# The transposed image of a per-channel circular convolution, laid out with its channels innermost

## The chip, the cores and the metric

The kernel runs on all 8 cores of one Trainium2 chip. The batch of 32 images is split evenly, 4 to a core, and the cores exchange nothing. The metric is the device time of one execution in microseconds (us), taken on the slowest core; the figure quoted for a kernel is the median of its runs.

## What is computed

Input `x` is 32 images of 96 channels by 56 x 56 pixels, in fp32. Two residual blocks follow each other:

```python
x = x + _L0_conv_ref(_gn(x), weight, bias, meta_pe)
x = x + _L1_conv_ref(_gn(x), qkv_w, proj_w, ..., fc1_w, fc1_b, fc2_w, fc2_b)

def _L0_conv_ref(x, weight, bias, meta_pe):      # weight (96, 1, 56, 1)
    x = x + meta_pe
    x_cat = jnp.concatenate([x, x[:, :, :-1, :]], axis=2)
    out = jax.lax.conv_general_dilated(x_cat, weight, ..., feature_group_count=dim)
    return out + bias[None, :, None, None]
```

`_gn` is a group norm over 32 groups of 3 channels. The first block is a circular convolution along the height: for each channel a 56 x 56 circulant matrix applied to every column of the image. The second block is linear attention over the 3136 pixels of an image (8 heads of 12) plus a feed-forward net with 384 hidden units; it is not touched by the change and matters only as what follows.

## The kernel before

**Layout.** The four images live in SBUF as `x1`, 96 channels on the partitions and 3136 pixels along each. The second block walks them in 28 tiles of 448 pixels, one slot of a software pipeline per tile; the first block (lines 600 to 640 on TensorE) is the subject here.

**The convolution.** The circulant product contracts over the height, so the height has to be on the partitions. It goes in three steps.

1. *Forward transposes* (`conv_fwd`, line 607). A quad is 8 neighbouring image columns. `scale_quad` (ScalarE, line 1202) with `add_position` (GpSimd, line 1371), or `normalise_quad` (VectorE, line 948) alone, writes the normalised quad with the position term into a ring `xg` (it lies in the tile `first`, by which name the profile calls it); both read `x1` column by column, so with a step of 56 elements. TensorE transposes it in 4 pieces of two columns each: out come 120 partitions (56 heights of one column at 0 to 55, 56 of the other at 64 to 119) by 4 x 96 channels in a PSUM bank. `quad_out` (ScalarE, line 1173) copies these 384 elements a partition into `xt`. There are 7 quads an image, 28 in all.
2. *Products* (`conv`, line 628). Two images form a group, 56 column pairs. One part handles 8 channels: for each channel `c` and each half of the partitions one fp32 product, with the circulant `circ[:, c, :]` (in the tile `shared`) as the stationary operand, 56 x 56, and the channel's 56 columns of `xt` as the moving one. That is 16 products a part, each in two records, so 32 records a part; 12 parts a group, 24 in all. `conv_out` (ScalarE, line 1181) copies the part's 448 elements a partition back to the place in `xt` that they came from.
3. *Back transposes* (`conv_back`, line 640). For each quad 4 transposes with `xt` as the stationary operand: 96 channels of one column pair, 120 partitions; the moving operand is the identity. `conv_add` (VectorE, line 953) adds the result and the bias to `x1`, reading PSUM with a step of 64 elements and `x1` in runs of 8.

**The tile of the change** is `xt`, 120 partitions by 96 channels by 112 column pairs. In the kernel before the column pairs are innermost:

```python
xt = sb("xt", [CTOK, C, B * WP])
```

So line 1173 writes with a step of 112 elements, line 628 reads its moving columns side by side, line 1181 writes them side by side, and line 640 reads its stationary columns with a step of 112 elements.

**What sets the order.** `OPENING` (line 187 on) is one hand-made list of steps which all engines walk, each doing its own share of a step: the stages of images 0 and 1, the 12 parts of group 0 with the work of images 2 and 3 threaded between them (`BETWEEN`, line 169), then the back transposes of image 0 alternating with 8 parts of group 1. The last 4 parts and the other back transposes are placed at gaps of the slots of the main loop (`PARTS`, `at`). Ahead of many steps a `keep` entry has TensorE multiply an all-zero bf16 tile, `idle`, into the bank `p_ch` (line 555, 128 x 512 each); of these products nothing is used. In the main loop there are two such ahead of each part.

**Banks.** In the opening the steps of TensorE go round three PSUM banks, `p_conv`, `p_hid1` and `p_hid0` (the profile calls the last two `p_hid`); `bank_for` makes a step wait until the last user of its bank has been copied out. In the main loop they have `p_conv` alone. Before the back transposes of a group, TensorE waits for the `conv_out` of the group's last part; before its first product, for the `quad_out` of all its quads.

Of the kernel before, what the change touches and what calls it, by code (L numbers as in the profile page):

```python
# [39 lines left out]
IMAGES, C, S = 32, 96, 56  # L40
B = IMAGES // CORES
# [10 lines left out]
CH = 4  # L52
# [3 lines left out]
WP = S // PAIR  # L56
# [9 lines left out]
CTOK = SECOND + S  # L66
# [171 lines left out]
def build(nc, x, circ_d, pe_d, consts, qkv_w, proj_w, vecs_d, fc1_w, fc1_b, fc2_w, out):  # L238
# [3 lines left out]
    with ExitStack() as ctx:  # L242
        def sb(name, shape, dt=F32):
            return ctx.enter_context(nc.sbuf_tensor(name, shape, dt))
# [4 lines left out]
        def sem(name):  # L249
            return ctx.enter_context(nc.semaphore(name))  # L250
# [3 lines left out]
        ident = const[:, K_ID:K_ID + 128]  # L254
# [5 lines left out]
        circ = shared[0:CTOK, VQ_RING + 2 * O_RING - circ_rows:].rearrange("p r f -> p (r f)")[:, 0:C * S].rearrange("p (c h) -> p c h", c=C)  # L260
# [17 lines left out]
        xg = first[0:C, 0:XG_RING * quad_cols].rearrange("p (n k r h) -> p n k r h", k=CH, r=PAIR, h=SECOND)  # L278
        sqr = first[0:TOK, 0:k_cols].rearrange("p (k c) -> p k c", k=CH)
        kv = first[0:TOK, k_cols:3 * k_cols].rearrange("p (n k c) -> p n k c", n=2, k=CH)  # L280
        xt = sb("xt", [CTOK, C, B * WP])


        xs = sb("xs", [C, 2, TILE])
# [57 lines left out]
        s_conv, s_conv_out, s_back, s_back_out = sem("s_conv"), sem("s_conv_out"), sem("s_back"), sem("s_back_out")  # L342
# [58 lines left out]
        def chunks(ap):  # L401
            return ap.rearrange("p (k f) -> p k f", k=CH)
# [15 lines left out]
        def xt_quad(i, q):  # L418
            w = WP * i + CH * q
            return slice(w, w + CH)  # L420


        def quad_count(i, q):
            return QUADS * i + q + 1
# [17 lines left out]
        def part_count(g, p):  # L442
            return CONV_PARTS * g + p + 1
# [43 lines left out]
        def is_early(step):  # L487
            return step in OPENING

        bank_of, last_in_bank = {}, {}  # L490
# [60 lines left out]
        def _(pe):  # L551
            def keep_clock(dst, count):

                for _ in range(count):
                    pe.matmul(dst[:], idle[:, 0:128], idle[:], start=True, stop=True)  # L555
# [27 lines left out]
            def bank_for(step):  # L583

                if last_in_bank[step] is not None:
                    pe.wait_ge(*emptied(last_in_bank[step]))
                return bank_of[step]
# [22 lines left out]
            def conv(g, p):  # L610

                dst = bank_for(("conv", g, p))
                if p == 0:
                    for i in CONV_GROUPS[g]:
                        pe.wait_ge(s_fwd_out, quad_count(i, QUADS - 1))
                    if g == 0:
                        for r in range(len(COLUMNS)):
                            pe.wait_ge(s_circ[r], 16)
                w = WP * CONV_GROUPS[g][0]
                N, n_ch = WP * len(CONV_GROUPS[g]), CONV_CH  # L620
                if not is_early(("conv", g, p)):
                    keep_clock(dst, KEEP_LATE)

                pe.matmul(dst[0:C, 0:1], ident[0:C, 0:C], ident[0:C, 0:1], start=True, stop=True)
                for k in range(n_ch):
                    c = n_ch * p + k
                    for r in COLUMNS:
                        mm = pe.matmul(dst[r:r + S, N * k:N * k + N], circ[r:r + S, c, :], xt[r:r + S, c, w:w + N],  # L628
                                       start=True, stop=True)
                mm.then_inc(s_conv, 1)  # L630

            def conv_back(i, q):

                dst = bank_for(("back", i, q))
                if q == 0:
                    g = next(g for g, images in enumerate(CONV_GROUPS) if i in images)
                    pe.wait_ge(s_conv_out, part_count(g, CONV_PARTS - 1))
                for k in range(CH):
                    t = PAIR * SECOND * k
                    mm = pe.transpose(dst[0:C, t:t + CTOK], xt[:, :, WP * i + CH * q + k], ident[0:CTOK, 0:CTOK])  # L640
                mm.then_inc(s_back, 1)

            def conv_step(step):
                if step[0] in PE_STEPS:
                    PE_STEPS[step[0]](*step[1:])

            PE_STEPS = dict(setup=setup, mean=gn_mean, var=gn_var, fwd=conv_fwd, conv=conv, back=conv_back)

            def to_tokens(n):
# [517 lines left out]
        def _(act):  # L1167
# [2 lines left out]

            def quad_out(i, q):
                act.wait_ge(s_fwd, quad_count(i, q))
                nc.scalar.copy(xt[:, :, xt_quad(i, q)].rearrange("p c k -> p k c"),
                               chunks(bank_of["fwd", i, q][0:CTOK, 0:CH * C])).then_inc(s_fwd_out, 1)

            def conv_out(g, p):

                act.wait_ge(s_conv, part_count(g, p))
                w = WP * CONV_GROUPS[g][0]
                N, n_ch = WP * len(CONV_GROUPS[g]), CONV_CH  # L1180
                nc.scalar.copy(xt[:, n_ch * p:n_ch * (p + 1), w:w + N],
                               bank_of["conv", g, p][0:CTOK, 0:n_ch * N].rearrange("p (c n) -> p c n", c=n_ch)).then_inc(s_conv_out, 1)

            def setup(phase):

# [11 lines left out]
            def scale_quad(i, q):  # L1197

                if not on_vector(i, q):
# [3 lines left out]
                                         scale=gn_a["in"][:, i, :]).then_inc(s_scaled, 1)  # L1203

            ACT_STEPS = dict(setup=setup, scale=scale_quad, fwd=quad_out, conv=conv_out)

            def conv_step(step):
# [307 lines left out]
```

## Time and profile before

| | us |
|---|---|
| median of 3 runs | 443.33 |
| lowest, highest | 442.96, 445.83 |
| the profiled execution's own time | 445.87 |
| its span, first to last instruction, slowest core | 444.1 |
| spans of the 8 cores | 438.4 to 444.1 |

Over the span TensorE's matmuls are busy for 376.8 us (85%), VectorE for 357.5 (81%), ScalarE for 267.3 (60%), GpSimd for 244.1 (55%). PE stands for TensorE's matmuls, PEld for its weight loads, DVE for VectorE, ACT for ScalarE, POOL for GpSimd; L628 is line 628. Matmuls are pipelined, and a record's duration holds the way through the array, so the work of a series is told by the distance of its starts rather than by the duration of one. "PEclk" is the share of full speed that TensorE's clock was granted. The convolution's work ends, apart from late back transposes, about 102 us into the span.

### The profile page before, as it was taken

What the parts mean: (1) busy time and instruction counts of PE and PEld (TensorE: products, weight loads), DVE (VectorE), ACT (ScalarE), POOL (GpSimd) and SP (SyncE); (2) the same over time, 40 slices, a digit from 0 to 9 for tenths busy, and PEclk for the clock granted to TensorE, in tenths of its full rate; (3) what the DMA queues carried; (4) which work ended last, traced back from release to release, by engine and by line L of the source; (5) the groups of instructions that cost most, each with busy time, mean ns of one, the idle gap of its engine ahead of it and who ended that gap; (6) DMA issues with size and microseconds to landing.
All of it is one profiled execution on the core that took longest, in us unless ns stands there. A gap on an engine that the chain in (4) does not pass through costs nothing.

```text
span 444.1 us, 8603 instructions; the slowest of 8 cores (438.4 to 444.1 us)
## 1 busy us (share of the span) xinstructions
PE 376.8 (85%) x2881; PEld 303.8 (68%) x2881; DVE 357.5 (81%) x917; ACT 267.3 (60%) x607; POOL 244.1 (55%) x330
## 2 busy tenths in 40 slices
PE   7579989989769777976989898989898888888896
PEld 2456778778667666866767776777677677776752
DVE  6376676459788887776798999999979989999896
ACT  1477485368446555545767777777666677775542
POOL 0243130036564755355577777777777777777723
PEclk9676999999678787667998999999989999999999
DMA  8994000000000000000000000030000002000006
GB/s 207 210 192 105 3 4 1 3 1 1 1 1 1 1 1 0 1 0 1 1 1 1 1 1 1 0 110 1 1 1 2 1 17 93 2 1 1 1 1 217
DMA packets 3335, 13.26 MB, mean 30 GB/s; under 512 B 1228, under 2 KB 2316, under 8 KB 2604
## 3 DMA queue, kind: packets, MB, share of 16 engines
q1 hardware_dynamic: 3292, 12.72, 11.6%
q8 instruction: 23, 0.38, 0.4%
q14 instruction: 20, 0.16, 0.1%
HBM read 7.91 MB, written 4.82 MB: 29 GB/s over the span
## 4 chain that ended last, share of the span: by engine, by line
PE 51%; issue 15%; DVE 15%; ACT 9%; POOL 5%; DMA 2%; SPq 1%; POOLq 0%; ACTq 0%; DVEq 0%
PE p_out L674 5%; DVE y L1020 5%; PE p_out L675 4%; PE p_out L676 4%; PE p_tok L660 3%; PE p_ch L555 3%; PE p_qkv L674 3%; PE p_qkv L675 3%; PE p_hid L628 3%; PE p_qkv L676 3%; PE p_hid L674 3%; PE p_hid L676 3%; PE p_hid L675 3%; DMA b<-in_fc_b 2%; PE p_out L721 2%
## 5 line engine op out<-in xcount | busy, mean ns | idle before, releaser
L1244 ACT ACTIVATE first<-p_qkv 112x192 f32<-112x192 f32 x112 | 36.7, 328 | 69.5 <-PE p_qkv L676 67.6
L1385 POOL TENSOR_TENSOR ln_r<-ln_ve,pool_k 112x4 f32<-112x4 f32 x28 | 28.2, 1008 | 69.7 <-DVE ln_ve L983 69.7
L449 POOL TENSOR_TENSOR hid_lo<-hid,hid_hi 128x448 fp32r<-128x448 f32 x55 | 63.5, 1171 | 0.6 <-ACT hid_hi L1258 0.5
L1258 ACT CAST hid_hi<-hid 128x448 fp32r<-128x448 f32 x84 | 48.1, 574 | 25.8 <-PE p_out L676 24.9
L1251 ACT ACTIVATE hid<-p_hid,b 128x448 f32<-128x448 f32 x84 | 53.4, 636 | 11.6 <-PE p_hid L676 9.2
L1394 POOL TENSOR_TENSOR xn_lo<-xn,xn_hi 96x448 fp32r<-96x448 f32 x28 | 31.8, 1136 | 33.5 <-ACT xn_hi L1228 33.5
L674 PE MATMUL p_out<-hid_lo,w_2p_hi 128*96 128x448 f32 x84 | 37.3, 444 | 14.2 <-issue 14.2
L1020 DVE SCALAR_TENSOR_TENSOR y<-ss,seed 112x96 int32<-112x96 int32 (+1 forms) x31 | 44.4, 1434 | 0.7
L660 PE MATMUL p_tok<-const,xs 96*112 96x96 f32 x112 | 16.7, 280 | 29.1 <-DVE a_acc L1047 23.2
L660 PEld LDWEIGHTS p_tok<-const,xs 96*112 96x112 f32 x112 | 11.6, 150 | 42.5 <-issue 42.4
L674 PE MATMUL p_qkv<-w_qkv_lo,xn_hi 96*112 96x288 f32 x112 | 39.3, 351 | 0.4 <-POOL xn_lo L1394 0.4
L1025 DVE TENSOR_TENSOR y_t<-y 112x96 f32<-112x96 f32 (+1 forms) x62 | 36.8, 593 | 0.2
L675 PE MATMUL p_qkv<-w_qkv_hi,xn_hi 96*112 96x288 f32 x112 | 36.3, 324 | 0.0
L676 PE MATMUL p_qkv<-w_qkv_hi,xn_lo 96*112 96x288 f32 x112 | 35.9, 321 | 0.0
L999 DVE TENSOR_REDUCE ss<-first 112x32 f32<-112x384 f32 x56 | 30.7, 548 | 6.4 <-ACT first L1245 6.4
L1245 ACT COPY first<-p_qkv 112x192 f32<-112x192 f32 x112 | 35.5, 317 | 0.0
L675 PE MATMUL p_out<-hid_hi,w_2p_hi 128*96 128x448 f32 x84 | 35.1, 418 | 0.0
L674 PE MATMUL p_hid<-xn_lo,w_hi 96*128 96x448 f32 x84 | 35.0, 417 | 0.0
L676 PE MATMUL p_out<-hid_hi,w_2p_lo 128*96 128x448 f32 x84 | 34.9, 415 | 0.0
L675 PE MATMUL p_hid<-xn_hi,w_hi 96*128 96x448 f32 x84 | 32.3, 384 | 0.0
L676 PE MATMUL p_hid<-xn_hi,w_lo 96*128 96x448 f32 x84 | 32.3, 384 | 0.0
L555 PE MATMUL p_ch<-idle 128*128 128x512 bf16 x89 | 30.9, 460 | 1.2 <-DVE idle L870 1.2
(171 smaller groups left out, 1057.1 us busy)
## 6 DMA issues: line engine op xcount, KB each, us to landing
x<-in_x SPq DMA_DIRECT2D x3, 1176.0 KB, 20.4
out<-x SPq DMA_DIRECT2D x3, 1176.0 KB, 6.3
shared<-in_circ SPq DMA_DIRECT2D x2, 1176.0 KB
out<-x SPq DMA_DIRECT2D x7, 168.0 KB, 2.9
x<-in_x SPq DMA_DIRECT2D x3, 336.0 KB, 4.6
hid<-in_fc_w SPq DMA_DIRECT2D x2, 144.0 KB, 5.4
const<-in_consts SPq DMA_DIRECT2D x1, 208.0 KB, 4.6
x<-in_x SPq DMA_DIRECT2D x1, 168.0 KB, 6.5
```

The lines of the kernel that those rows point to most:

```text
L449: ops.tensor_tensor(hid_lo[:, m], hid[:, m], hid_hi[:, m].bitcast(F32), ALU.subtract).then_inc(s_hid_lo[m], 1)
L555: pe.matmul(dst[:], idle[:, 0:128], idle[:], start=True, stop=True)
L660: mm = pe.transpose(p_tok[0:TOK, C * k:C * k + C], xs[:, n % 2, TOK * k:TOK * k + TOK], ident[0:C, 0:C])
L674: pe.matmul(dst, l_hi, r_lo, start=first, stop=False)
L675: pe.matmul(dst, l_hi, r_hi, start=False, stop=False)
L676: return pe.matmul(dst, l_lo, r_hi, start=False, stop=last)
L1020: dve.scalar_tensor_tensor(out=yr.bitcast(I32), in0=part.bitcast(I32), scalar=-0.5, in1=seed[:, used], op0=ALU.mult, op1=ALU.add).then_inc ...
L1025: dve.tensor_tensor(y_t[:, used], yr, yr, ALU.mult).then_inc(s_newton, 1)
L1244: nc.scalar.activation(sqr[:, k, :], src[0:TOK, 0:2 * C], ACT.Square, scale=ROOT_SCALE)
L1245: nc.scalar.copy(kv[:, n % 2, k, :], src[0:TOK, C:3 * C]).then_inc(s_kv, 1)
L1251: nc.scalar.activation(hid[:, m], p_hid[(HM * n + m) % 2][:, 0:TILE], ACT.Silu, bias=b_1[:, m:m + 1]).then_inc(s_silu, 1)
L1258: nc.scalar.copy(hid_hi[:, m], hid[:, m]).then_inc(s_hid_hi, 1)
```

## The change

`xt` becomes 120 partitions by 112 column pairs by 96 channels, and the four places that use it follow. Line numbers stay as they are, and on each engine the same instructions stand in the same order; only their access patterns differ.

```diff
-        xt = sb("xt", [CTOK, C, B * WP])
+        xt = sb("xt", [CTOK, B * WP, C])
@@ conv (TensorE, line 628)
-                        mm = pe.matmul(dst[r:r + S, N * k:N * k + N], circ[r:r + S, c, :], xt[r:r + S, c, w:w + N],
+                        mm = pe.matmul(dst[r:r + S, N * k:N * k + N], circ[r:r + S, c, :], xt[r:r + S, w:w + N, c],
                                        start=True, stop=True)
@@ conv_back (TensorE, line 640)
-                    mm = pe.transpose(dst[0:C, t:t + CTOK], xt[:, :, WP * i + CH * q + k], ident[0:CTOK, 0:CTOK])
+                    mm = pe.transpose(dst[0:C, t:t + CTOK], xt[:, WP * i + CH * q + k, :], ident[0:CTOK, 0:CTOK])
@@ quad_out (ScalarE, line 1173)
-                nc.scalar.copy(xt[:, :, xt_quad(i, q)].rearrange("p c k -> p k c"),
+                nc.scalar.copy(xt[:, xt_quad(i, q), :],
                                chunks(bank_of["fwd", i, q][0:CTOK, 0:CH * C])).then_inc(s_fwd_out, 1)
@@ conv_out (ScalarE, line 1181)
-                nc.scalar.copy(xt[:, n_ch * p:n_ch * (p + 1), w:w + N],
-                               bank_of["conv", g, p][0:CTOK, 0:n_ch * N].rearrange("p (c n) -> p c n", c=n_ch)).then_inc(s_conv_out, 1)
+                nc.scalar.copy(xt[:, w:w + N, n_ch * p:n_ch * (p + 1)],
+                               bank_of["conv", g, p][0:CTOK, 0:n_ch * N].rearrange("p (c n) -> p n c", c=n_ch)).then_inc(s_conv_out, 1)
```

After it, line 1173 writes 384 elements side by side; line 628 reads its 56 moving columns with a step of 96 elements (384 bytes); line 1181 reads PSUM with a step of 56 elements and writes `xt` in runs of 8, a step of 96 between them; line 640 reads 96 stationary columns side by side.

## Rows read from the trace of the kernel before

**Rows 1.** Busy time by stretch (us): PE, PEld, DVE, ACT, POOL with instructions; PEclk, DMA share, GB/s.
```profile
18.60:41.20 22.60, 18.35 (x92) 12.29 (x90) 16.56 (x29) 18.17 (x22) 9.97 (x9) 0.65 0.86 175
41.20:52.40 11.20, 11.20 (x229) 9.05 (x228) 5.56 (x16) 5.02 (x9) 2.17 (x3) 0.99 0.02 5
52.40:58.90 6.50, 5.18 (x92) 4.21 (x91) 5.16 (x8) 4.60 (x7) 2.79 (x3) 1.00 0.00 0
58.90:68.40 9.50, 9.43 (x173) 7.88 (x172) 7.16 (x8) 7.29 (x11) 1.35 (x1) 1.00 0.02 4
68.40:72.40 4.00, 3.69 (x32) 2.88 (x32) 1.37 (x4) 3.24 (x5) 0.00 (x0) 1.00 0.00 0
72.40:86.60 14.20, 14.18 (x304) 12.04 (x303) 8.10 (x18) 4.92 (x9) 0.55 (x1) 1.00 0.01 2
```

**Rows 2.** The chain of waits in order of time: start us, us, what.
```profile
34.17 1.49 ACT xt L1173 x2
35.65 1.02 ACT first L1202
...
41.45 0.97 PE p_conv L628 x32
...
55.19 1.21 ACT first L1202
...
92.56 0.54 ACT xt L1181
...
96.09 0.99 PE p_conv L628 x32
97.10 0.54 ACT xt L1181
```

**Rows 3.** ScalarE's copies and VectorE's like operations: count | busy us, mean ns | idle before.
```profile
L1173 ACT COPY xt<-p_hid 120x384 f32<-120x384 f32 x19 | 15.4, 823 | 4.4 <-PE p_hid L607 4.2
L1188 ACT COPY hid<-p_qkv 96x384 f32<-96x384 f32 x1 | 0.5, 475 | 15.4 <-PE p_qkv L572 15.4
L1202 ACT ACTIVATE first<-x,gn_b_in,gn_a_in 96x448 f32<-96x448 f32 x10 | 12.1, 1219 | 0.0
L1219 ACT ACTIVATE xs<-x,gn_b_mid,gn_a_mid 96x448 f32<-96x448 f32 x8 | 6.1, 766 | 0.0
L948 DVE SCALAR_TENSOR_TENSOR first<-x,gn_a_in,pe_s 96x448 f32<-96x448 f32 x18 | 19.4, 1108 | 3.5 <-PE p_hid L607 3.4
L1066 DVE SCALAR_TENSOR_TENSOR x<-p_out,b,x 96x448 f32<-96x448 f32 x5 | 3.4, 677 | 5.4 <-PE p_out L676 5.4
L953 DVE SCALAR_TENSOR_TENSOR x<-p_conv,vecs,x 96x448 f32<-96x448 f32 x11 | 7.4, 675 | 7.6 <-PE p_conv L640 7.6
```

**Rows 4.** Timeline around the end of the first group's products: start us, us, engine, line.
```profile
68.42 0.53 ACT L1181 COPY xt<-p_hid 120x448 f32<-120x448 f32 x1 [0.55 <-PE p_hid L628]
68.89 0.81 ACT L1173 COPY xt<-p_hid 120x384 f32<-120x384 f32 x1
69.76 0.55 PE L607 MATMUL p_hid<-const,first 96*120 96x96 f32 x4 [0.20 <-ACT xt L1173]
70.16 1.49 ACT L1173 COPY xt<-p_hid 120x384 f32<-120x384 f32 x2
70.41 0.65 PE L640 MATMUL p_conv<-const,xt 120*96 120x120 f32 x4
71.06 1.20 PE L640 MATMUL p_hid<-const,xt 120*96 120x120 f32 x7
```

**Rows 5.** Weight loads of lines 640 and 669: count, duration ns min/median/max, first and last start us.
```profile
L640 PEld LDWEIGHTS p_conv<-const,xt x92: 158/160/203, 70.4 to 303.7; 120*96 120x96 f32 x92
L669 PEld LDWEIGHTS p_ch<-const,xn_t x112: 123/125/132, 90.3 to 400.5; 112*96 112x96 f32 x112
```

**Rows 6.** The first products of one part, at the full clock: start us, us, count.
```profile
72.38 0.31 PE L628 MATMUL p_conv<-xt,shared 56*56 56x56 f32 x4
72.38 0.36 PE L628 MATMUL p_conv<-xt,shared 56*56 56x56 f32 x6
```

## The prediction

> **What bounds the kernel now.** I read the busy time by stretch first, to see in which stage of the convolution which engine is full; then the chain of waits, to see on which of the four changed lines it really stands; then the groups of instructions by shape, to price accesses with a step; and last single records, where a median says too little.
>
> The stretches [rows 1] show TensorE full from 41.2 to 52.4 us (11.20 of 11.20), from 58.9 to 68.4 (9.43 of 9.50) and from 72.4 to 86.6 (14.18 of 14.20). These are the stretches with the circulant products. ScalarE has room there: 5.02 of 11.20, 7.29 of 9.50, 4.92 of 14.20. In the other three stretches (18.6 to 41.2, 52.4 to 58.9, 68.4 to 72.4) TensorE waits now and then, and ScalarE is busy for 18.17 of 22.60, 4.60 of 6.50 and 3.24 of 4.00. The chain says the same: 20 of the 24 parts of line 628 are on it, the first at 41.45 and the last at 96.09, 0.97 to 0.99 us each [rows 2], while the copies of line 1173 are on it only in the waiting stretches. So what happens to the products counts nearly in full, and what happens to ScalarE's copies counts only at the seams.
>
> **Line 1173, `quad_out`, 28 copies.** The copy with a step of 112 elements takes 823 ns for 384 elements; a copy of 384 elements from PSUM, side by side, takes 475, lines 1173 and 1188 [rows 3]. Each copy thus loses 0.35 us, 9.7 us of ScalarE's time in all. Where does it show?
> - 18.6 to 41.2. The chain holds a pair of copies at 34.17 (1.49 us) and behind it the scaling at 35.65 [rows 2]. The second copy of the pair waits for its own transposes as well, so I count one copy's gain less a little overlap of neighbours: 0.25 us. From there to 41.2 TensorE leads.
> - 52.4 to 58.9. The scaling at 55.19 [rows 2] stands in ScalarE's queue right behind one copy of line 1173: 0.25 to 0.35, and I take 0.3.
> - 68.4 to 72.4. Here `quad_out` sets the pace [rows 4]. The last `conv_out` starts at 68.42, the first of four `quad_out` at 68.89, and the last two stand at 70.16 for 1.49. The fourth group of forward transposes (69.76) waits for the first copy (68.89 + 0.81 = 69.70), and the three groups of back transposes (70.41, then two from 71.06 on, about 0.65 apart) each wait for one of the later copies. The distance of two copies is 0.47 behind the contiguous one of 448 elements, which takes 0.53, so neighbours overlap by 0.06; with 0.475 a copy the four would stand 0.41 apart: 68.89, 69.30, 69.71, 70.12, the last ending at 70.60. The third group of back transposes can then start at about 70.66, where it now waits until the last copy ends at 70.16 + 1.49 = 71.65. Gain 1.0. What is late next: the copies are still level with TensorE there, so ScalarE and TensorE end together and nothing more comes of it.
> - In the three full stretches the gain is hidden behind TensorE: nothing.
>
> Sum for line 1173: 0.25 + 0.3 + 1.0 = 1.55 us.
>
> **Line 640, back transposes, 28 groups of four.** Loading 96 stationary columns takes 160 ns (median) with the step and 125 without it [rows 5]: 35 ns, or 0.37 ns a column, which is close to one clock at 2.4 GHz (0.42). Within a group the loads lie under the transposes before them, so only the first load is open: 28 x 0.035 = 1.0 us, if all groups were on the path. Those up to 102 us mostly are, the later ones about half the time; I take 0.6. Both ends: 0 and 1.0.
>
> **Line 1181, `conv_out`, 24 copies.** After the change it reads PSUM with a step of 56 elements and writes runs of 8. No ScalarE instruction of the trace does this; `conv_add` on VectorE (line 953) does nearly the same (448 elements, PSUM with a step of 64, SBUF in runs of 8) and takes 675 ns, against 677 for line 1066, which takes everything side by side [rows 3]. That is the nearest row: cost 0. The far end is what a step of 56 elements in an SBUF read costs ScalarE, 1219 - 766 = 453 ns for 448 elements, lines 1202 and 1219 [rows 3]; 0.45 more a copy. This copy is on the path three times: at 68.42 [rows 4], at 92.56 and at 97.10 [rows 2]. So 0 to 1.35 us, and I take 0. In the full stretches the cover is ScalarE's idle half.
>
> **Line 628, the products: the step in the moving columns.** This decides. 16 products in 32 records a part; records go in pairs (the two halves of the partitions), and two more records move the end of a series from 0.31 to 0.36 us [rows 6]: 0.05 us a pair for 56 columns. The clock is granted in full there (PEclk 1.00 in rows 1), which is 2.4 GHz; two clocks a column are 56 x 0.83 = 47 ns, so an fp32 record takes a column every two clocks. The trace shows no moving operand with a step. What it shows of steps:
> - ScalarE reading SBUF: (1219 - 766) / 448 = 1.01 ns more an element; VectorE reading SBUF, lines 948 and 1066: (1108 - 677) / 448 = 0.96; ScalarE writing: (823 - 475) / 384 = 0.91 [rows 3].
> - TensorE reading the stationary operand: 0.37 ns more [rows 5]; if a column side by side takes one clock, 0.42 ns, that makes 0.79.
>
> The last is the nearest: same engine, same memory, same tile. By it TensorE gets a column with a step every 0.79 ns, and the products ask for one every 0.83 ns. So if each moving column is fetched once and held for its two clocks, the step costs nothing; I take that. If the two clocks are two sweeps over the columns, each column is fetched twice, and a record takes four clocks a column: 47 ns more a pair. The far ends: below nothing is excluded (reading side by side cannot be the slower way for the moving operand), above stands 1.01 x 56 = 57 ns a pair, 0.9 us a part, 18 us on 20 parts.
>
> The Trainium skill, "Advanced Engine Details and Errata", section "Memory Cachelines", speaks against the change: SBUF has cachelines of 16 bytes, at least two hits on one are needed to hide the memory's latency, and a different cacheline at every access costs. A step of 96 elements would pay on every column. Rows 3 and 5 agree with it for ScalarE, VectorE and the stationary operand; whether a consumer of half the rate pays too, they don't show. By that rule at its plainest the result would be that of the first rival below.
>
> **Sum.** 1.55 + 0.6 + 0 + 0 = 2.15 us gained. Against the profiled execution, 445.87, that makes 443.7; its time is 2.5 above the median of the runs shown, 443.33, and no stage of the difference touches the change, so I forecast 443.3 - 2.15 = 441.2. A measurement of this kernel can tell about 1% (4.4 us) from no change, so this would read as the same.
>
> **Rivals.**
> - *The products pay for the step (slower).* One mechanism: each record of line 628 takes longer for its 56 columns, in a stage where TensorE is full. It decides as soon as a fetch with a step takes longer than the record's two clocks a column. For it: three of four kinds of access to SBUF pay about 1 ns an element, and 20 parts are on the chain. Against it: TensorE's own reads pay only 0.37. Price at two sweeps: 16 x 0.047 = 0.75 us a part, 20 x 0.75 = 15 us; less the 2.15 gained: 456.2. At 0.37 ns on top of every column: 16 x 56 x 0.37 = 0.33 us a part, 6.6 in all, 447.8; at 0.9 a part 459.
> - *`conv_out` pays for the step in PSUM.* For it: ScalarE pays for steps in SBUF both ways. Against it: line 953. Price 1.35: 442.5.
> - *The change doesn't speed `quad_out` up*, because what makes line 1173 slow is something other than the step. Line 1188 is a single row, 96 partitions and not 120. Only the 0.6 of line 640 stays: 442.7.
>
> **How the numbers follow.** Forecast 0.55, products pay 0.33, `conv_out` 0.07, `quad_out` 0.05. The forecast's own range is 438.6 to 443.3. Its upper end is nothing gained. Its lower end has five more copies of line 1173 on the path in the waiting stretches (5 x 0.35 = 1.75), the rest of line 640's 1.0 (0.4), and the 0.4 by which the lowest run shown, 442.96, lies under the median. The range for 8 in 10 has to take in most of the first rival, its price at two sweeps and the two other rivals' 1.3 on top: 438.6 to 457.5. Slower by over 1% is only that rival: 0.34 with a small rest. Faster by over 1% would need twice the gain I can find: 0.05, the lower end of the forecast's range. Within 1%: 0.61.
>
> **What would show it.** Right: line 1173 at 475 to 500 ns; line 640's loads at about 125; line 1181 near 532 (its 0.53); a part of line 628 still 0.97 us on the chain and 0.05 between pairs; back transposes from about 69.9 on, and the stretch 68.4 to 72.4 shorter by 1.0. Wrong: a part of line 628 at 1.7 us or more with ScalarE waiting longer for it; then TensorE stays full, and the stretches 41.2 to 52.4, 58.9 to 68.4 and 72.4 to 86.6 grow by 0.75 a part. A `conv_out` near 980 ns would show the second rival, a `quad_out` still near 820 the third.

## The result, and the profile after

The changed kernel takes 457.4 us (median of 4 runs, 454.66 to 458.29), the kernel before beside it 443.54 (4 runs, 442.96 to 445.83). The ratio estimated from all these runs is 1.0292, with a 95% interval of 1.0242 to 1.0343, which is 12.95 us more (the two medians lie 13.9 apart; differences further down are taken from such ratios too). It is slower. The forecast, 441.2 and the same, was wrong in its direction; the time lies just inside the range (438.6 to 457.5), 1.2 us from the price of the first rival. The profiled execution took 454.66 us, with a span of 452.9 on the slowest core.

The single instructions of the four changed lines come first. By line, with count, duration in ns (min/median/max), first and last start:

```profile
L628 PEld LDWEIGHTS p_hid<-xt,shared x448: 122/143/144, 42.2 to 94.6; 56*56 56x56 f32 x150
L628 PE MATMUL p_hid<-xt,shared x448: 270/270/283, 42.2 to 94.7; 56*56 56x56 f32 x150
L640 PEld LDWEIGHTS p_conv<-const,xt x92: 122/126/204, 75.0 to 312.5; 120*96 120x96 f32 x92
```

ScalarE's two copies, from the groups by shape of the first 160 us (count | busy us, mean ns | idle before):

```profile
L1173 ACT COPY xt<-p_hid 120x384 f32<-120x384 f32 x19 | 9.0, 479 | 7.9 <-PE p_hid L607 7.9
L1181 ACT COPY xt<-p_hid 120x448 f32<-120x448 f32 x14 | 7.4, 532 | 23.4 <-PE p_hid L628 23.4
```

Three of four are as forecast: line 1173 fell from 823 to 479 ns [rows 3], line 640's loads from 160 to 126 [rows 5], and line 1181 stays at its 0.53 us [rows 4], although it now reads PSUM with a step of 56. The fourth isn't. The chain of waits (start us, us, what) gives the price of a part:

```profile
39.68 1.72 PE p_conv L628 x32
...
42.23 1.67 PE p_hid L628 x32
...
93.27 1.68 PE p_hid L628 x32
...
101.76 1.70 PE p_conv L628 x32
103.48 0.54 ACT xt L1181
```

A part took 0.97 us [rows 2] and takes 1.67 now: 0.70 more, over 16 pairs of records 44 ns a pair. By the starts of its records in the trace, a pair side by side has 52 ns (rows 6, rounded, give 50); with the step it has 96, which is 1.7 ns for each of 56 columns. That chain holds 23 of the 24 parts, where the chain before held 20: the longer a part, the more of them lead. The stretches show the same (us; PE, PEld, DVE, ACT, POOL with instructions; PEclk, DMA share, GB/s):

```profile
39.70:57.00 17.30, 17.30 (x261) 14.41 (x261) 7.47 (x18) 5.02 (x9) 2.67 (x3) 1.00 0.01 2
57.00:73.60 16.60, 16.52 (x230) 14.06 (x229) 10.50 (x12) 8.93 (x17) 3.14 (x3) 1.00 0.01 2
73.60:76.70 3.10, 3.10 (x32) 2.79 (x34) 1.06 (x2) 2.09 (x5) 0.00 (x0) 1.00 0.00 0
```

TensorE is full, at the full clock, and ScalarE has over two thirds of the first of these stretches free. The gaps of TensorE in the middle of the first group's products, 1.32 us of the stretch 52.4 to 58.9 [rows 1], are all but gone: the slower products give the others time to be ready. The seam behind them shows the gain of the copies (timeline: start us, us, engine, line):

```profile
73.61 0.53 ACT L1181 COPY xt<-p_hid 120x448 f32<-120x448 f32 x1 [1.89 <-PE p_hid L628]
74.07 0.48 ACT L1173 COPY xt<-p_hid 120x384 f32<-120x384 f32 x1
74.45 0.49 ACT L1173 COPY xt<-p_conv 120x384 f32<-120x384 f32 x1
74.82 0.88 ACT L1173 COPY xt<-p_hid 120x384 f32<-120x384 f32 x2
75.44 0.98 PE L640 MATMUL p_hid<-const,xt 120*96 120x120 f32 x8
...
76.63 0.58 PE L628 MATMUL p_conv<-xt,shared 56*56 56x56 f32 x8
```

The four copies stand 0.38 apart (0.41 was forecast), and the last two groups of back transposes run without a gap from 75.44. From the last `conv_out` to the next product it is 76.63 - 73.61 = 3.02 us, where it was 72.38 - 68.42 = 3.96 [rows 4, 6]: 0.94 gained, 1.0 forecast.

**The books.** 20 to 23 parts at 0.70 us are 14.0 to 16.1 us. The other three lines give back 2.5 to 3.0, as two experiments below show. That makes 11.0 to 13.6; 12.95 were measured (10.7 to 15.2 by the interval). The traces bear the first figure out. Here are the records of line 628 in `p_conv`, whose first and last start bound all the products, for the kernel before, the changed one, and the changed one with its products side by side (the next experiment):

```profile
L628 PE MATMUL p_conv<-xt,shared x320: 212/212/253, 41.4 to 101.0; 56*56 56x56 f32 x160
L628 PE MATMUL p_conv<-xt,shared x320: 270/270/336, 39.6 to 113.2; 56*56 56x56 f32 x160
L628 PE MATMUL p_conv<-shared x320: 212/212/253, 38.5 to 96.2; 56*56 56x56 f32 x160
```

That is 59.6, 73.6 and 57.7 us. With the layout changed, the step alone makes this stretch 15.9 us longer, and 23 x 0.70 is 16.1. The whole change makes it 14.0 longer.

### The profile page after: what moved, and what is told of

Its sections match the earlier page's. It is cut to its first block, busy times and chain, and to the rows that moved or that the text cites. A ratio compares the mean times of both kernels' runs of the same rounds, so it can differ in the third digit from the quotient of the medians.

```text
span 452.9 us, 8603 instructions; the slowest of 8 cores (445.0 to 452.9 us)
## 1 busy us (share of the span) xinstructions
PE 390.0 (86%) x2881; PEld 316.9 (70%) x2881; DVE 357.6 (79%) x917; ACT 259.0 (57%) x607; POOL 243.4 (54%) x330
## 4 chain that ended last, share of the span: by engine, by line
PE 55%; issue 14%; DVE 14%; ACT 8%; POOL 5%; DMA 1%; SPq 1%; POOLq 0%; ACTq 0%; DVEq 0%
PE p_hid L628 5%; PE p_out L674 5%; DVE y L1020 4%; PE p_out L675 4%; PE p_out L676 4%; PE p_ch L555 3%; PE p_conv L628 3%; PE p_tok L660 3%; PE p_qkv L674 3%; PE p_qkv L675 3%; PE p_qkv L676 3%; PE p_hid L674 3%; PE p_hid L676 3%; PE p_hid L675 2%; PE p_out L721 2%
```

## The experiments

The theory after the result: TensorE fetches a moving column from SBUF at a fixed price when each one lies in another piece of memory, and the products wait for it; all the rest of the change is a small gain. The rivals: the rest of the change costs something too; the price is one of two sweeps over the columns and thus of clocks, as the first rival of the prediction had it; or it belongs to the moving operand's own path, so that stationary operands are spared.

**One part undone: products side by side, in the changed kernel.** Line 628 multiplies with the circulant's columns in place of `xt`'s, all else stays as changed.

```diff
-  xt[r:r + S, w:w + N, c]
+  circ[r:r + S, (c + 1) % C, :]
```

> The changed kernel, but each product takes 56 moving columns side by side, out of the circulant tile, so the convolution computed is another one and the products no longer read xt. Theory one (the step in the moving columns is the whole loss): a part of line 628 is back at 0.97 us, line 1173 stays at 478 ns and line 640's weight loads at 126, and the time is the 443.5 of the kernel before less the 2.15 of the prediction's other terms, 441.4. Rival (something else of the layout costs, or its gains don't reach the end): 443.5 or more.

441.76 us (10 runs) beside 444.3, ratio 0.9932, 0.99 to 0.9965. The products are as before:

```profile
L628 PE MATMUL p_hid<-shared x448: 212/212/253, 40.3 to 80.2; 56*56 56x56 f32 x150
```

So the whole loss hangs on line 628's step, and without it this kernel is 3.0 us (1.6 to 4.4) under the kernel before, where the prediction had 2.15.

**One part alone: products with a step, in the kernel before.** The same products read the circulant with a step of 56.

```diff
-  xt[r:r + S, c, w:w + N]
+  circ[r:r + S, 0:N, c % S]
```

> The kernel before, but each product takes 56 moving columns with a step of 56 elements, out of the circulant tile, so the convolution computed is another one. Theory one: a part of line 628 takes 1.67 us instead of 0.97 at this step too, in another tile; 20 parts on the path at 0.70 each are 14.0 us, and the time is 457.5. That is what the change cost and more, since nothing is gained on ScalarE. Rival (the loss hangs on the layout of xt or on the step of 96): near 443.5, or a part's time far from 1.67.

465.24 us (4 runs) beside 444.3, ratio 1.0474, 1.0428 to 1.0521: 21 us, more than the 14 to 16 that a step of 96 costs alone, and more than was expected. The records are longer than the changed kernel's 270, and a part on the chain has 1.82:

```profile
L628 PE MATMUL p_hid<-shared x448: 282/284/287, 41.5 to 98.2; 56*56 56x56 f32 x150
```

0.85 x 20 to 23 parts = 17.0 to 19.6 us of the 21. A step of 56 is thus dearer than one of 96. The price depends on the step, and which steps are cheap became the next question.

**Twelve steps in one kernel.** Each part takes its moving columns from the flat circulant, with a step of its own, in the second group in reverse order; the idle products of the tile `idle`, four ahead of a part in place of three, read 256 bf16 columns with steps 1, 2, 4, 8 in turn. Only the main lines are shown, here and in the next diffs.

```diff
+ STEPS = (1, 2, 3, 4, 5, 6, 8, 12, 16, 32, 56, 96)
+ step = STEPS[p] if g == 0 else STEPS[-1 - p]
+ flat = circ.rearrange("p c h -> p (c h)")[:, 0:(N - 1) * step + 1:step]
-  xt[r:r + S, c, w:w + N]
+  flat[r:r + S]
...
-  pe.matmul(dst[:], idle[:, 0:128], idle[:], start=True, stop=True)
+  pe.matmul(dst[:, 0:256], idle[:, 0:128], idle[:, 0:255 * s + 1:s], start=True, stop=True)
```

> Measures steps by themselves, in the kernel before with products that take their moving columns out of the circulant tile with a step that differs from part to part: 1, 2, 3, 4, 5, 6, 8, 12, 16, 32, 56, 96 elements in the first group, the same backwards in the second. The idle bf16 products have 256 moving columns and steps of 1, 2, 4, 8. The convolution computed is another one, and the total time tells nothing. Theory two sweeps (an fp32 record goes over its columns twice, and a column with a step takes two clocks each time): a pair goes from 51.5 ns at step 1 to about 97 from step 4 on, and a bf16 record of 256 columns, which takes one clock a column, from about 109 ns to 216 at step 8. Theory one fetch of fixed length (about 1.7 ns a column, as on ScalarE and VectorE): the pair is at 97 as well, but the bf16 record goes to about 430. If two neighbours in one 16 byte piece are enough, fp32 at step 2 and bf16 at step 4 cost nothing.

The granted clock (the column behind PEld) over stretches of core 3, with the products' busy time and records:

```profile
38.90:41.00 2.10, 1.74 (x32) 1.57 (x32) 0.50 0.01 4
85.80:99.30 13.50, 10.75 (x192) 9.38 (x192) 1.00 0.01 2
112.90:114.50 1.60, 1.44 (x32) 1.25 (x32) 1.00 0.00 0
117.60:118.80 1.20, 1.04 (x32) 0.91 (x32) 1.00 0.05 14
```

And parts from the timeline of the same core. The first is step 1 of the first group, at half the clock; below it, at the full clock, steps 96, 56, 16, 3, 2 and 1 of the second group:

```profile
38.99 1.74 PE L633 MATMUL p_conv<-shared 56*56 56x56 f32 x32
...
85.89 1.74 PE L633 MATMUL p_conv<-shared 56*56 56x56 f32 x32
88.23 1.89 PE L633 MATMUL p_hid<-shared 56*56 56x56 f32 x32
93.06 1.74 PE L633 MATMUL p_conv<-shared 56*56 56x56 f32 x32
112.97 1.44 PE L633 MATMUL p_conv<-shared 56*56 56x56 f32 x32
117.69 1.04 PE L633 MATMUL p_conv<-shared 56*56 56x56 f32 x32
121.65 1.04 PE L633 MATMUL p_conv<-shared 56*56 56x56 f32 x32
```

Core 5 had half the clock to the end of its first group. There, a stretch, the parts with steps 32 and 56 in it, and the one with step 96 just behind it:

```profile
70.00:80.00 10.00, 10.00 (x99) 8.70 (x98) 5.04 (x6) 5.06 (x8) 0.00 (x0) 0.50 0.01 2
...
71.58 1.79 PE L633 MATMUL p_hid<-shared 56*56 56x56 f32 x32
76.01 1.93 PE L633 MATMUL p_hid<-shared 56*56 56x56 f32 x32
...
80.59 1.79 PE L633 MATMUL p_hid<-shared 56*56 56x56 f32 x32
```

Step 1: 1.04 us at the full clock, 1.74 at the half. Step 56: 1.89 and 1.93. Step 96: 1.74 and 1.79. The price of a step is a time (within 3%), not a number of clocks, so two sweeps of so many clocks are out. Step 2 costs nothing; step 3 costs 0.40, somewhat over half; 96 and 16 cost 0.70. One figure orders them. In pieces of 16 bytes, 56 fp32 columns touch 28 at step 2, 42 at step 3 and 56 from step 4 on; at 1.7 ns a piece that is 48, 71 and 95 ns a pair. The records themselves need 52. So step 2 is hidden, step 3 gives (1.44 - 1.04) / 16 = 25 on top of 52, 77 (6 more than the figure says), and step 96 gives 96. Pieces of 8 bytes would charge step 2 in full, and pieces of 32 would spare step 4, which took 1.85 us a part at half the clock, where steps 1 to 3 took 1.74: 16 bytes is the size that fits.

The four idle bf16 products tell the same on core 0, one, two, three and four of them counted from the same start (windows that end behind each), at a granted clock of 1.00:

```profile
73.47 0.27 PE L558 MATMUL p_ch<-idle 128*128 128x256 bf16 x1
73.47 0.39 PE L558 MATMUL p_ch<-idle 128*128 128x256 bf16 x2
73.47 0.61 PE L558 MATMUL p_ch<-idle 128*128 128x256 bf16 x3
73.47 1.06 PE L558 MATMUL p_ch<-idle 128*128 128x256 bf16 x4
```

The second (step 2, 64 pieces) adds 0.12 us, the third (step 4, 128 pieces) 0.22, the fourth (step 8, 256 pieces) 0.45. 0.22 / 128 and 0.45 / 256 are 1.7 and 1.8 ns a piece again, with another type, and each column read in one record. These are differences of modelled ends; by the starts of the records, which hold no model, step 2 takes 0.114 us and step 4 0.206, or 1.6 ns a piece. The step 4 was expected to cost nothing if two neighbours in a piece were enough, and it nearly doubles the time.

**A whole kernel at step 2, and at step 3.** The kernel before, its products reading the circulant with the step:

```diff
-  xt[r:r + S, c, w:w + N]
+  circ.rearrange("p c h -> p (c h)")[r:r + S, c:c + (N - 1) * 2 + 1:2]
```

and the same with 3.

> The kernel before, with products that take 56 moving columns at a step of 2 elements out of the circulant tile (another convolution). Theory one fetch per 16 byte piece: two fp32 columns share a piece, 1.7 ns for two is what the products ask for anyway, a part stays at 0.97 us and the time at that of the kernel before, within 0.5%. Rival (any step costs): 10 us more or over.

> The kernel before, with products that take 56 moving columns at a step of 3 elements (another convolution). Three of four columns open a new piece: a pair at full clock goes from 51.7 to 77.3 ns, 0.41 us a part, and where the clock is granted at half it costs nothing, as a pair takes 93 there anyway. If time follows the price of a part times the 20 parts on the path, this is 8.2 us over the kernel before: ratio 1.018. Rival (the change's loss came from something other than the length of the parts, such as the clock): no fixed relation, ratio near 1.00 or near 1.03.

Step 2: 444.84 us (8 runs) beside 442.97, ratio 1.0042, 1.0022 to 1.0062, and records as before. Step 3: 452.41 (4 runs), ratio 1.0231, 1.0199 to 1.0262; its part on the chain has 1.36 where it had 0.97. The records of step 2, then of step 3:

```profile
L628 PE MATMUL p_hid<-shared x448: 207/210/257, 41.3 to 83.4; 56*56 56x56 f32 x150
```

```profile
L628 PE MATMUL p_hid<-shared x448: 239/243/271, 42.1 to 90.4; 56*56 56x56 f32 x150
```

The order of the three prices, nothing, somewhat over half, whole, holds in whole kernels. Both lie some 2 us above what their parts add up to (0 of 1.9 us, and 0.39 x 20 to 22 = 7.8 to 8.6 of 10.2), as the kernel with step 56 does. What these three share is that the products read the circulant in a kernel otherwise as before. The traces do not show such a cost among the products: from the first start to the last they take 59.9 us with step 2 and 59.6 in the kernel before. Where the 1.9 us lie was not found, and if the reading of the circulant is behind them, the 3.0 us of the flat products understate the gain by as much.

**The stationary operand of a product.** Is it the moving operand's own path? Ahead of each part stand 8 products with 96 stationary columns, read with a step, and 16 moving ones, in 16 records.

```diff
+ LOAD_STEPS = (1, 2, 3, 4, 5, 6, 8, 12, 16, 32, 48, 56)
+ flat = circ.rearrange("p c h -> p (c h)")[0:S, 0:(C - 1) * step + 1:step]
+ for _ in range(8):
+     pe.matmul(dst[0:C, 0:16], flat, circ[0:S, 0, 0:16], start=True, stop=True)
```

> Measures steps in the stationary operand. The kernel before computes as it did; ahead of each part's products TensorE does 8 more fp32 products of 16 moving columns, with 96 stationary columns out of the circulant tile at a step that differs from part to part: 1, 2, 3, 4, 5, 6, 8, 12, 16, 32, 48, 56 elements in the first group, backwards in the second. The moving side is so short that the load sets the distance of two records. The total tells nothing. Theory own path (a weight load fetches a column with a step in about 0.8 ns, half of what a moving column needs, as the 35 ns of line 640 said): the distance goes from about 43 ns at step 1 to about 80 from step 4 on. Theory one memory (every fetch of a 16 byte piece takes 1.7 ns and line 640 hid the rest): it goes to about 165.

From core 5's timeline: steps 1, 2, 3 and 32 of the first group, all with a granted clock of 1.00 in their stretches, then step 32 of the second group, at 0.50:

```profile
38.51 1.53 PE L629 MATMUL p_conv<-shared 56*96 56x16 f32 x16
41.78 1.59 PE L629 MATMUL p_hid<-shared 56*96 56x16 f32 x16
45.11 2.27 PE L629 MATMUL p_hid<-shared 56*96 56x16 f32 x16
90.52 2.78 PE L629 MATMUL p_hid<-shared 56*96 56x16 f32 x16
...
125.02 2.79 PE L629 MATMUL p_hid<-shared 56*96 56x16 f32 x16
```

The same picture: step 2 free or nearly, step 3 between, from step 4 on the whole price, alike at both clocks. By the starts of the records, one comes every 85 ns at step 1, and every 163 at step 32: 163 / 96 = 1.7 ns a column. It is one price for both operands of a product. The rival with a path of its own for the moving operand fell.

**The stationary operand of a transpose.** Then why did line 640 pay so little? The same with 8 transposes, one record each:

```diff
+     pe.transpose(dst[0:C, 0:S], flat, ident[0:S, 0:S])
```

> As load_steps, with 8 transposes in place of the 8 products ahead of each part: 96 stationary columns out of the circulant tile at steps of 1, 2, 3, 4, 5, 6, 8, 12, 16, 32, 48, 56 elements, 56 moving columns of the identity (47 ns at full clock). In load_steps a plain fp32 product's load of 96 columns took 85 ns at step 1 and 163 to 180 from step 4 on, 1.7 ns a column; line 640's loads, with a step of 112, came every 102 ns or faster. Theory a transpose's load is another thing (one record, not two, and a column with a step in about 0.8 ns): the distance is about 50 ns at step 1 and about 80 at steps of 4 and over. Theory line 640 hid it (the load takes 163 ns there too, and something else made room): about 165.

Core 7, all at the full clock: steps 48, 6, 2 and 1 of the second group.

```profile
86.57 0.88 PE L629 MATMUL p_hid<-const,shared 56*96 56x56 f32 x8
98.82 1.03 PE L629 MATMUL p_hid<-const,shared 56*96 56x56 f32 x8
115.92 0.93 PE L629 MATMUL p_conv<-const,shared 56*96 56x56 f32 x8
120.96 0.59 PE L629 MATMUL p_conv<-const,shared 56*96 56x56 f32 x8
```

By the starts of the records 49 ns at step 1, 85 at step 48, 90 at step 2, 103 at step 6. A column with a step thus costs a transpose 0.9 to 1.1 ns, some half of what it costs a product; and step 2, free for a product, costs it as much as most others. Transposes follow a rule of their own. Line 640, whose loads the prediction took as the nearest row, is a transpose. Behind the first one of a group its records start 102 ns apart, in the kernel before and in the changed one, so a load of 85 to 90 ns is hidden there.

**ScalarE's writes in runs.** `quad_out` in the kernel before, with its writes in runs of 1, 2, 4 and 2 elements for images 0 to 3.

```diff
-  nc.scalar.copy(xt[:, :, xt_quad(i, q)].rearrange("p c k -> p k c"),
-                 chunks(bank_of["fwd", i, q][0:CTOK, 0:CH * C])).then_inc(s_fwd_out, 1)
+  run = RUNS[i]
+  nc.scalar.copy(xt[:, :, xt_quad(i, q)].rearrange("p c (a k) -> p a c k", k=run),
+                 bank_of["fwd", i, q][0:CTOK, 0:CH * C].rearrange("p (a k c) -> p a c k", k=run, c=C)).then_inc(s_fwd_out, 1)
```

> The kernel before, only quad_out writes in runs of 1 column for the first image, 2 for the second and the fourth, 4 for the third, reading PSUM in the order that this asks for. If ScalarE's writes follow the same rule as TensorE's moving reads (a 16 byte piece of SBUF takes some 1.7 ns whatever is used of it, and two fp32 neighbours hide it), line 1173 takes 823 ns in the first image, about 480 in the second, third and fourth. If a jump costs by itself, 2 columns cost half of the difference: about 650.

442.29 us in one run, beside 442.97. ScalarE's timeline, a copy with runs of 1, of 2 and of 4:

```profile
26.99 0.80 ACT L1175 COPY xt<-p_conv 120x384 f32<-120x384 f32 x1
34.37 0.48 ACT L1175 COPY xt<-p_hid 120x384 f32<-120x384 f32 x1
58.35 0.48 ACT L1175 COPY xt<-p_hid 120x384 f32<-120x384 f32 x1
```

Two neighbours are enough for ScalarE too, and the step in PSUM that such a copy reads with costs it nothing.

**What beats both.** If ScalarE pays for a step in SBUF and not for one in PSUM, the layout need not change at all: in the kernel before, line 1173 writes its runs of 4 innermost and takes the step on the PSUM side.

```diff
-  nc.scalar.copy(xt[:, :, xt_quad(i, q)].rearrange("p c k -> p k c"),
-                 chunks(bank_of["fwd", i, q][0:CTOK, 0:CH * C])).then_inc(s_fwd_out, 1)
+  nc.scalar.copy(xt[:, :, xt_quad(i, q)],
+                 chunks(bank_of["fwd", i, q][0:CTOK, 0:CH * C]).rearrange("p k c -> p c k")).then_inc(s_fwd_out, 1)
```

> The kernel before with its layout kept; only quad_out walks channel by channel, reading PSUM with a step of 96 elements and writing runs of 4 columns. Theory: a step in PSUM costs ScalarE nothing (line 1181 took 532 ns with and without), and what cost was a jump in SBUF at every element; so line 1173 falls from 823 to 478 to 560 ns, the parts stay at 0.97, and the time falls by the 1.55 us of the prediction's term for line 1173: 442.0. Rival: a run of 4 elements still pays a jump in four, line 1173 stays over 700 and the time at 443.5.

441.65 us (12 runs) beside 444.3, ratio 0.9943, 0.9914 to 0.9972: faster than the kernel before by 2.5 us (1.2 to 3.8, an interval that leaves out zero) and than the changed one by some 15. It has the copies of the change and the products of before:

```profile
L1173 ACT COPY xt<-p_hid x19: 457/479/510, 20.2 to 69.4; 120x384 f32<-120x384 f32 x19
```

It also prices line 1173 alone, and the rest of the flat kernel's 3.0, some 0.5, would be line 640's. The two intervals overlap, so that share is not shown.

## Why the prediction was wrong

- *What bounds the kernel.* Right. TensorE is full where the products are, and what happens to them counts nearly in full: parts of 1.67 us in place of 0.97 made 12.95 us. 20 parts were counted, and 23 came onto the chain.
- *Line 1173, 1.55 us.* Right in kind and near in size: 479 ns of 475 to 500, 0.94 of the 1.0 at the seam behind the first group. Alone it measured 2.5 (1.2 to 3.8).
- *Line 640, 0.6 us.* Right as far as it can be seen. Its loads did fall to 126 ns, and only the first of a group was open: by the starts of the records it now precedes the second by 144 ns, where it was 180, the 35 ns of the prediction. Its share of the time is too small to be told apart.
- *Line 1181, nothing.* Right: 532 ns. VectorE's line 953 was a good row for it.
- *Line 628, nothing.* This is the step that failed. The prediction said of line 640 "The last is the nearest: same engine, same memory, same tile", took 0.79 ns for a column with a step from it and set that under the 0.83 that a product asks for. Measured, a product's column with a step takes 1.7 ns, on either operand; 0.79 to 0.9 is what a transpose's takes. Engine, memory and tile were the same, the kind of operation was not. In the sum the term is 14.0 to 16.1 us in place of 0. The farther rows, 0.91 to 1.01 ns an element on top for ScalarE and VectorE [rows 3], were the better ones: on top of its 52 ns a pair, a product pays 44 / 56 = 0.79 more a column. The bound taken from them, 57 ns a pair, held.
- *The first rival* had the place, the sign and its condition right, a fetch that takes longer than the record's two clocks a column, and was given 0.33. The mechanism behind the price that came near (two sweeps, 0.75 a part, 456.2) was not right: four clocks a column would follow the clock, and step 56 takes 1.89 us at the full clock and 1.93 at the half. Its other two prices, 0.33 and 0.9 a part, lie on either side of the measured 0.70. That the price per piece of memory lies so near to four clocks at 2.4 GHz was chance.
- *The other rivals*: `conv_out` paid nothing for PSUM, and `quad_out` was sped up in full.

The prediction gave the rule of the Trainium skill, "Advanced Engine Details and Errata", section "Memory Cachelines", as what speaks against the change, and then let a row of the wrong kind outweigh it. By that rule (pieces of 16 bytes, two hits on one to hide the latency) fp32 columns at step 2 are free and at step 96 pay; the runs agree, with 1.04 us a part at step 2 and 1.74 at step 96. For the bf16 product the measurement decides against its second half: at step 4 there are two hits on each piece, and it takes 0.22 us where step 2 takes 0.12 (by the records' starts 0.206 and 0.114).

## What to carry to other kernels

Take the price of an access from an instruction of the same kind in the same role, a product's from a product's; a row of another kind, even on the same engine, is a guess and not a bound. Keep at least two fp32 neighbours together wherever TensorE's products read SBUF or ScalarE writes it, and where a transposition of elements must be paid somewhere, let the copy out of PSUM read with the step: for ScalarE it was free at each of the steps tried here. When a change moves a cost from an engine with room to the one that is full, weigh the second by its highest bound first.

## What the runs showed of the hardware that was not expected

- A step costs TensorE's products a time for each piece of 16 bytes, some 1.7 ns, at either level of the clock. At half the clock a part of fp32 products takes 1.74 us side by side and 1.79 with a step of 96, so the step is nearly free there.
- Steps 4, 5, 6, 8, 12 and 56 cost a little more than 16, 32 and 96 (up to 1.89 us a part against 1.74; step 4, seen at half the clock alone, 1.85 against 1.79 for 96). Why stays open.
- Loading a transpose's stationary columns takes 0.9 to 1.1 ns for each with any step from 2 on, a product's 1.7 to 2.1 from step 4 on and nearly nothing on top at step 2. Why the two differ stays open.
- Not tried: a layout of `xt` that keeps two neighbours together for both of its readers, since the stationary operand of line 640 can have one step only; and two tiles, one for each reader.
